# Key scores ahead of query scores in the interleaved passes of two attention stages

## The diff under test

In each pair of passes the key part is emitted ahead of the query part: in the rows stage within each of the four groups, in the causal stage within each of the four score groups and each of the four mask steps. The waits ahead of the pair and the counts that announce the results stay on the same matmuls.

```diff
--- before.py
+++ after.py
@@ -1352,6 +1352,16 @@
                             pe.wait_ge(p_ready, TICKS * i + n)
                     for g in range(G):
                         cols = slice(g * P, (g + 1) * P)
+                        if y:
+                            i, n = y
+                            tok = slice(n // 2 * P, n // 2 * P + P)
+                            for b in range(2):
+                                r = PAIRS[n % 2][b]
+                                rows = slice(W * r, W * r + MAXROW + 1)
+                                last = mm(psK[:, b, cols], strips[rows, i % STRIPS, 1, g, tok],
+                                          strips[rows, i % STRIPS, 0, g, tok], start=True, stop=True)
+                            if g == G - 1:
+                                last.then_inc(k_ready, 1)
                         if x:
                             i, n = x
                             tok = slice(n // 2 * P, n // 2 * P + P)
@@ -1362,16 +1372,6 @@
                                           strips[rows, i % STRIPS, 1, g, tok], start=True, stop=True)
                                 if g == G - 1:
                                     last.then_inc(q_ready, 1)
-                        if y:
-                            i, n = y
-                            tok = slice(n // 2 * P, n // 2 * P + P)
-                            for b in range(2):
-                                r = PAIRS[n % 2][b]
-                                rows = slice(W * r, W * r + MAXROW + 1)
-                                last = mm(psK[:, b, cols], strips[rows, i % STRIPS, 1, g, tok],
-                                          strips[rows, i % STRIPS, 0, g, tok], start=True, stop=True)
-                            if g == G - 1:
-                                last.then_inc(k_ready, 1)
 
                 def values_of(i, t):
                     pe.wait_ge(p_ready, TICKS * i + 2 * t + 2)
@@ -1822,22 +1822,22 @@
                             pe.wait_ge(p_ready, TICKS * i + n)
                     for j in range(4):
                         for b in range(2):
+                            if y:
+                                key_part(y[0], y[1], b, j)
+                        for b in range(2):
                             if x:
                                 query_part(x[0], x[1], b, j)
+                    for c in range(4):
                         for b in range(2):
                             if y:
-                                key_part(y[0], y[1], b, j)
-                    for c in range(4):
+                                last = key_mask(y[1], b, c)
+                                if c == 3 and b == 1:
+                                    last.then_inc(k_ready, 1)
                         for b in range(2):
                             if x:
                                 last = query_mask(x[1], b, c)
                                 if c == 3:
                                     last.then_inc(q_ready, 1)
-                        for b in range(2):
-                            if y:
-                                last = key_mask(y[1], b, c)
-                                if c == 3 and b == 1:
-                                    last.then_inc(k_ready, 1)
 
                 def values_of(i, g):
                     pe.wait_ge(p_ready, 6 * i + (4 if g < 2 else 6))
```

## The program it belongs to

```python
# rows stage (_L1_attn_a_ref)
fetch = _sparsify(xn, sl)
q = (xn @ Wq + bq).reshape(sl, bs, H, DH)
k = (fetch @ Wk + bk).reshape(PF, sl, bs, H, DH)
v = (fetch @ Wv + bv).reshape(PF, sl, bs, H, DH)
scores = jnp.einsum('sbhd,psbhd->sbhp', q, k) * scale
attn = jax.nn.softmax(scores, axis=-1)
out = jnp.einsum('sbhp,psbhd->sbhd', attn, v).reshape(sl, bs, e)
return residual + out @ Wo + bo

# causal stage (_L1_attn_b_ref)
Q = _apply_rope(Q, cos, sin)
K = _apply_rope(K, cos, sin)
scores = jnp.einsum('bhqd,bhkd->bhqk', Q, K) * (1.0 / jnp.sqrt(hs))
scores = jnp.where(causal, scores, -10000000000.0)
att = jax.nn.softmax(scores, axis=-1)
y = jnp.einsum('bhqk,bhkd->bhqd', att, V)
```

## The kernel as it stood

| what | value |
|---|---|
| median of three runs | 3263.59 us (3258.41 to 3266.37) |
| profiled execution, its own time | 3270.2 us |
| span of its profile | 3268.0 us |
| TensorE matmul busy | 2381.4 us, 73% |
| VectorE busy | 1980.5 us, 61% |
| ScalarE busy | 1063.3 us, 33% |
| GpSimd busy | 998.2 us, 31% |
| first and last query matmul, rows stage | 1938.1 and 2131.5 us |
| first and last query matmul, causal stage | 2605.3 and 2840.2 us |

### One profiled run, no edit

How to read it: one execution, slowest core, us unless ns; L and a number is a source line. 1 busy time by engine, 2 the same in 40 slices (tenths; PEclk the granted TensorE clock), 3 DMA queues, 4 the chain that set the end, 5 groups by cost and what they waited for, 6 DMA issues and landing times. The chain is left out here.

```text
span 3268.0 us, 54826 instructions
## 1 busy us (share of the span) xinstructions
PE 2381.4 (73%) x20202; PEld 1671.8 (51%) x20202; DVE 1980.5 (61%) x4546; ACT 1063.3 (33%) x1939; POOL 998.2 (31%) x1651
## 2 busy tenths in 40 slices
PE   4599999999995869999987749960256278740454
PEld 2477666766664536666655537740144155520343
DVE  4588888888886456676634565649522266559321
ACT  3222222222222325555543326730122056620222
POOL 1344444444442121111100040000266465300465
PEclk9799999999996879999988858975565579865676
DMA  1644444444441000000000000010255100010453
GB/s 56 139 91 90 92 90 92 91 91 91 90 83 41 10 1 2 2 2 2 2 9 7 8 7 4 4 53 0 67 103 99 44 4 4 4 52 0 103 106 65
DMA packets 229199, 155.29 MB, mean 48 GB/s; under 512 B 119456, under 2 KB 219088, under 8 KB 224848
## 3 DMA queue, kind: packets, MB, share of 16 engines
q1 hardware_dynamic: 203600, 135.06, 18.5%
q0 software_dynamic: 16896, 12.60, 2.9%
q10 hardware_dynamic: 8448, 4.20, 0.4%
HBM read 127.56 MB, written 23.21 MB: 46 GB/s over the span
## 5 line engine op out<-in xcount | busy, mean ns | idle before, releaser
L2283 POOL TENSOR_TENSOR cell1s_keep<-cell1s_S,cell1s_gate 128x256 f32<-128x256 f32 x512 | 315.3, 616 | 499.2 <-DVE cell1s_decay L2308 499.2
L2354 ACT ACTIVATE cell1s_psU<-cell1s_psP 128x256 f32<-128x256 f32 x512 | 188.4, 368 | 721.1 <-PE cell1s_psP L2377 721.1
L2377 PE MATMUL cell1s_psP<-cell_dm,cell_lhs 116*128 116x128 f32 x2048 | 364.1, 300 | 10.2 <-DMA cell_dm<-cell_v 6.9
L2377 PEld LDWEIGHTS cell1s_psP<-cell_dm,cell_lhs 116*128 116x128 f32 x2048 | 267.6, 190 | 187.7 <-DVE cell_dm L2316 165.5
L2364 PE MATMUL cell1s_psR<-cell1s_S,cell1s_lhs 128*72 128x128 f32 x2056 | 317.3, 277 | 58.8 <-DVE cell1s_S L2329 39.8
L2371 PE MATMUL cell1s_psP<-cell1s_decay,ident 128*128 128x256 f32 x1024 | 308.0, 383 | 6.6 <-DVE cell1s_decay L2308 6.6
L2364 PEld LDWEIGHTS cell1s_psR<-cell1s_S,cell1s_lhs 128*72 128x72 f32 x2056 | 231.1, 143 | 100.7 <-issue 84.3
L798 DVE TENSOR_REDUCE cluster_nmax<-cluster_psQ 128x2 f32<-128x512 f32 x256 | 165.1, 687 | 160.2 <-PE cluster_psQ L989 159.3
L2308 DVE TENSOR_TENSOR cell1s_decay<-cell1s_S,cell1s_gate 128x256 f32<-128x256 f32 x512 | 217.4, 425 | 32.8 <-DMA cell1s_gate<-cell_gate 13.2
L2329 DVE TENSOR_TENSOR cell1s_S<-cell1s_wt,cell1s_keep 128x256 f32<-128x256 f32 x512 | 214.8, 420 | 9.3 <-issue 0.2
L2322 DVE TENSOR_TENSOR cell1s_wt<-cell1s_psU,cell1s_gate 128x256 f32<-128x256 f32 x512 | 212.7, 415 | 9.9 <-ACT cell1s_psU L2354 9.3
(11 more groups left out here) (469 smaller groups left out, 4995.2 us busy)
## 6 DMA issues: line engine op xcount, KB each, us to landing
cell1s_gate<-cell_gate SPq DMA_DIRECT2D x128, 544.0 KB, 8.5
moe6e_w<-in_m_w SPq DMA_DIRECT2D x48, 256.0 KB, 2.9
moe8e_w<-in_m_w SPq DMA_DIRECT2D x48, 256.0 KB, 2.8
cell_lhs<-cell_kn SPq DMA_DIRECT2D x512, 8.0 KB
cell_dm<-cell_v SPq DMA_DIRECT2D x256, 8.0 KB
moe6e_w<-in_m_w SPq DMA_DIRECT2D x48, 64.0 KB, 3.0
moe8e_w<-in_m_w SPq DMA_DIRECT2D x48, 64.0 KB, 2.9
cell_v<-cell1p_raw SPq DMA_DIRECT2D x8, 256.0 KB, 2.5
```

Of the source, the lines that this page charges most:

```text
L2283: g.tensor_tensor(half(keep, h).rearrange("p q (n i) -> p q n i", n=BL), half(S, h).rearrange("p q (n i) -> p q n i", n=BL), om.unsqueeze( ...
L2354: nc.scalar.activation(psU[h][:, 0:256], psP[h][:, 0:256], ACT.Tanh).then_inc(u_ready[h], 1)
L2377: last = nc.tensor.matmul(psP[h][:, x * P:(x + 1) * P], lhs2[0:DEEP, k % 2, s, h, x], dm[0:DEEP, k % 2, s, h], start=False, stop=x == 1)
```

## Timing with the edit

About level: a run takes 0.21% less time than it did.

The changed kernel took 3256.84 us (median of 20 runs, 3249.31 to 3267.44) against 3263.24 us before (20 runs, 3254.70 to 3271.91): ratio 0.9979, 95% interval 0.9971 to 0.9988. That is 6.4 us less, 0.21%. The forecast was 3265 us, 1.8 us more, with a range down to 3257 us.

A forecast was written before the change was run, and what follows sets the result against it. It took rows pairs as held by TensorE itself (busy 163.1 of 167.0 us), causal pairs by TensorE waiting for the score readers; +0.5 and +1.3 summed to +1.8 us, giving 3265 us, 3257 to 3273 us in 8 of 10 cases.

The forecast's parts named there:

- the pairs give nothing: Rows and causal pairs: the change removes and adds no work, only moves the ends; within 0.3% given chance 0.82.
- trade the places of their ends: Both stages: VectorE's maximum, 0.10 us (rows) and 0.08 us (causal) ahead of ScalarE's exponential, was expected to swap with it.
- +0.5 and +1.3: Predicted net cost in us: +0.5 for the rows stage, where TensorE has only 3.9 us idle, +1.3 for the causal stage.
- the causal term: Causal stage: later maxima cost at most 3.9 us, an earlier copy of the strips returns 2.6 us, net about +1.3 us.
- 49 waits for the maxima: Causal stage: 49 query-pass starts waited for the maxima emptying their banks; 0.08 us later each costs at most 3.9 us.
- 32 waits for ScalarE's copy: Causal stage: 32 waits end with ScalarE's copy of the strips, behind the exponential; 0.08 us earlier each returns 2.6 us.
- the sum itself: Whole kernel: rows +0.5 us and causal +1.3 us, in all +1.8 us, 0.06%, below the 8 us spread.
- The way to a slower kernel: Both stages: the query-score-to-maximum loop binds every pass, 64 x 0.10 + 96 x 0.08 = 14 us, giving 3278 us.

## Afterwards

### Why the prediction was wrong

**That the pairs give nothing was right.** The pairs are the stretch of a stage in which a query pass and a key pass run together. It was said that key and query scores trade the places of their ends there, and that this costs more than it returns. In the traces ScalarE's exponential, which reads the key scores, starts 0.03 to 0.04 us ahead of VectorE's maximum, which reads the query scores, in most pairs, where it had been 0.08 to 0.10 us behind, and the pairs became longer: 0.9 us in the rows stage (167.3 to 168.2) and 0.35 us in the causal stage (202.81 to 203.16). Both figures return in the other traces where the clock rose at the same point of the pairs (rows 167.3 against 168.2, causal 202.7 to 202.9 against 203.2). Together that is +1.3 us, where +0.5 and +1.3 had been put on them. That the causal term came out too large is not explained by its working, which mixed two counts: its 49 waits for the maxima are of weight loads alone, its 32 waits for ScalarE's copy are 16 of weight loads and the same 16 of matmuls. With 16, the return is 1.3 us and the net +2.6, further from the 0.35 us measured. How far each wait grew was not measured.

**The step that failed is the sum itself.** It had terms for the pairs of the two stages and none for what follows them: that was put at nothing, without a word on TensorE's clock. The main cause of the measured gain is TensorE's clock in the rows stage behind the last pair: before, it fell from 2.4 to 1.2 GHz 9.7 us behind the last query matmul, and the key passes that run alone there took 20.9 us; after, it stayed up for 22.5 us and they took 16.4 us, and the close of the stage took 2.6 us less. 0.9 - 4.5 - 2.6 makes the 6.1 us by which the rows stage shrank (289.2 to 283.1 us, with rounding). That this lies near the 6.4 us between the medians is in part luck, as the two traces are 16.2 us apart and 7.9 of that lie in stages that the change leaves alone. With the change in the rows stage alone the whole kernel took 3251.67 us against 3259.44 (ratio 0.9973, 0.9963 to 0.9983); in the causal stage alone it made no measurable difference (1.0004, 0.9993 to 1.0014). The clock shows in all runs and not only in the traces: the mean granted clock was 0.8364 over 59 runs of the kernel before, 0.8397 over 20 of the changed one, 0.8398 with the rows change alone and 0.8362 with the causal change alone.

**The clock stays up because of where the pairs end, not because keys come first.** With the old order and three of the four groups of matmuls of one rows pair issued twice, so more work and no reordering, the kernel took 3249.90 us against 3258.01 (ratio 0.9977, 0.9962 to 0.9992), at a mean clock of 0.8390. With the new order in the rows stage and eleven groups issued twice it took 3266.63 us against 3258.47 (1.0028, 1.0017 to 1.0040), at a mean clock of 0.8357, and in its trace the clock was down for all 26.6 us of the key passes alone. Four groups issued twice with the old order gave 0.9991 (0.9977 to 1.0005), which settles nothing. In twenty-two rows stages of ten traces the outcome followed the distance from the last rise of the clock to the last query matmul, whichever order ran: from 154.13 to 154.85 us the clock fell 9.0 to 9.7 us later, from 154.89 to 155.05 us (four stages with the keys first, three with the queries first) it did not fall in the key passes, and at 155.16 us it fell after 5.3 us. In the two traces compared, the added 0.9 us in the pairs, the cost of the change, carried the rows stage from 154.17 to 155.01 us, across that edge. The change did not aim at this.

The Trainium skill, "TensorE: Matmul & The Clock Gate", section "What's actually happening", says that the clock follows how busy TensorE has been lately, in an activity window that is free-running, and that the moment of the transition depends on where in the window the first matmul lands. By that rule a shift can change a level later on, and the traces agree: the outcome went with the position of the pairs' end.

**The way to a slower kernel** that was named, the loop from query scores to maximum and back binding every pass (+14 us), did not come: the pairs grew by 1.3 us in sum. (Its 64 and 96 passes also count those that have no partner; 57 and 83 have one.)

**The range was too narrow.** Its 8 us rested on the spread of three runs. The twenty runs before spread over 17 us, and a fall of the clock earlier or later moved a rows stage by 6 to 12 us (283 to 295 us without added work), so the range left out the largest term that was open, and 3256.84 us lies just below its end of 3257.

Left open: what share of the scatter between runs the other stages' clock has, and whether the changed kernel crosses the edge in every run. Only one execution of each kernel was traced. In a kernel cut to the feed-forward, rows and causal stages five times over, the clock stayed up in three of five rows stages with the key scores first and in none of five with the query scores first. In the trace with the rows change alone the clock stayed up too, but at another distance (151.63 us), as it had risen later in the pairs. What sets that rise, and so the distance, is open.

### What to carry to other kernels

Where TensorE is nearly full but not quite, look at the granted clock behind a change as well as at the change: a shift of about a microsecond made the rows stage 6 us shorter in one trace here (0.9 us) and 4 us longer in another (1.07 us). Before a gain of a few tenths of a per cent is put down to an ordering, move the same stretch by a little useless work under the old order; if that gains as much, the order is not the reason, and the gain can be lost again with the next edit. Such an effect wants a wider range than the spread of a few runs of one kernel shows.

### What the runs showed of the hardware

The clock fell behind a stretch in which TensorE was far from idle. Kernel before, the 3.5 us up to the fall behind the last pair of the rows stage:

```profile
core 0: us, PE busy (x) PEld busy (x) DVE busy (x) ACT busy (x) POOL busy (x), PEclk, DMA share, GB/s
2137.70:2141.20 3.50, 2.91 (x40) 2.39 (x36) 0.55 (x2) 2.10 (x3) 0.00 (x0) 1.00 0.01 2
```

It was busy 2.91 of 3.50 us and issued 40 matmuls there. And very little parts a fall from none: of the five rows stages in one trace with the key scores first, one ended its pairs 154.85 us behind the last rise of the clock, and the clock fell 9.0 us later; another ended them at 154.89 us, and the clock stayed up for 22.6 us.

Stages repeated in one kernel repeat each other closely: with the stages cut to a chain and the query scores first, four of five rows stages show the last rise 150.83 to 150.86 us ahead of the last query matmul and the fall 9.6 us behind it, although the first three begin some 775 us apart. So the position is not a new draw in each stage, and a small change can move many samples the same way.
